# Value tiles across items, five subtractions on GpSimd, and a reordered start and seam in a text, image and joint encoder

## The diff under test

- The value projection goes by tiles of 128 rows, five a group, in items 1, 4, 5, 6 and 7; each of these items also has one norm or none on VectorE. VectorE adds the bias into a ring of three tiles, and DMA transfers copy each item's rows from there to its place in `v_tok`, one to three pieces an item.
- GpSimd subtracts the maxima of items 1, 4, 5, 6 and 7 (before: 1, 4, 6 and 7), and its bias addition behind the first norm comes one item later. The last two residual additions go from item 5 to item 6.
- On VectorE, the division of the weighted sums comes ahead of the keys; the scale of the keys moves into the mask constant.
- At the start, embedding rows are added tile by tile, the copies of the relative weights go first on VectorE, and the second layer's weights are loaded after the gathers.
- At the seam, the folding of the joint weights goes among the image tiles, the last three image tiles are done between the position scores of joint item 0, and only then does the joint loop begin, at step -1 instead of -3. The buffer for position scores is doubled.

```diff
+VALUE_AT = {1: (0, 2), 4: (0, 3), 5: (0, 4), 6: (1, 0), 7: (1, 1)}
-RESIDUAL_AT = {1: (0, 1), 4: (2,), 5: (3, 4)}
-POOL_SHIFT = (1, 4, 6, 7)
+RESIDUAL_AT = {1: (0, 1), 4: (2,), 6: (3, 4)}
+POOL_SHIFT = (1, 4, 5, 6, 7)
...
-PREP_TURNS = {1: 3, 3: 4}
+PREP_AT = {(1, 0): (0, 1), (1, 1): (2, 3), (1, 2): (4, 5)}
+EMBED_LAST = 18
...
-        steps = range(-3, B)
+        steps = range(-1, B)
...
+            for j in range(NTL):
+                sp.wait_ge(emb_in[j].sem, 48)
             load_layer(1)
...
+            def move_value(n):
+                s, i = n // G, n % G
+                need(sp, pv_ps, 0, n - RING + 1)
+                for j, p0, k, r0 in value_pieces(i):
+                    need(sp, v_sb, s, j + 1)
+                    sp.dma_start(v_tok[r0:r0 + k, n % RING, :, :].rearrange("p h e -> p (h e)"),
+                                 v_out[p0:p0 + k, (NTL * s + j) % 3, :, :].rearrange("p h e -> p (h e)")).then_inc(v_in[n % RING].sem, 16)
+
+            for t in range(-1, STEPS):
+                for i in range(G):
+                    if 0 <= G * t + i + 1 < G * STEPS:
+                        move_value(G * t + i + 1)
...
             def weighted(n):
 
-                pe.wait_ge(v_sb.sem, min(n + 3, G * STEPS))
+                value_moved(pe, n)
+                pe.wait_ge(v_sb.sem, valued_by[(n + 3) // G, (n + 3) % G])
...
-            def value(s, i):
-                l = s // GROUPS
-                cols = slice(i * TXT, (i + 1) * TXT)
-                need(pe, aT_sb, s, i - 2)
-                mm(bank[4][0:TXT, 0:D], hT[:, s % 2, 0, cols], wa[:, l % 2, A_V:A_V + D], start=True, stop=False)
-                mm(bank[4][0:TXT, 0:D], hT[:, s % 2, 1, cols], wa[:, l % 2, A_V + D:A_V + 2 * D],
-                   start=False, stop=True).then_inc(v_ps.sem, 1)
+            def value(s, j, n):
+                m, l = tile_rows(j), s // GROUPS
+                cols, out = slice(128 * j, 128 * j + m), bank[4][0:m, 0:D]
+                pe.wait_ge(wa_in[l % 2].sem, 16 * (l // 2 + 1))
+                pe.wait_ge(tr_sb.sem, 2 * transposed["h", s, j] + 2)
+                need(pe, aT_sb, 0, min(n - 2, G * STEPS))
+                need(pe, v_sb, s, j)
+                mm(out, hT[:, s % 2, 0, cols], wa[:, l % 2, A_V:A_V + D], start=True, stop=False)
+                mm(out, hT[:, s % 2, 1, cols], wa[:, l % 2, A_V + D:A_V + 2 * D], start=False, stop=True).then_inc(v_ps.sem, 1)
...
+            position_pair(0, 0)
+            embed_tile(EMBED_LAST)
+            position_pair(0, 1)
+            embed_tile(EMBED_LAST + 1)
...
+            for m in range(6):
+                dve.wait_ge(rel_ps.sem, m + 1)
+                V.tensor_copy(rel[:, m, :], bank[5 + m % 2][:, 0:NT]).then_inc(rel_ok.sem, 1)
+            embed_first(0)
+            embed_first(1)
             dve.wait_ge(consts_in.sem, 16)
             dve.wait_ge(mask_in.sem, 16)
...
                     if is_group(t):
                         mask_scores(t, i)
+                    if 0 <= n - 3 < G * STEPS:
+                        attend(n - 3)
                     if i == 1 and is_group(t):
                         keys(t, 1)
```

More of the change, by code:

```diff
@@ L213, in early_fusion @@
         rel_in_ok = sig("rel_in_ok", 16)
-        pos_row_in = sig("pos_row_in")
-        emb_in = [sig(f"emb_in{g}") for g in range(GROUPS)]
+        emb_in = [sig(f"emb_in{j}", 16) for j in range(NTL)]
         emb_done = sig("emb_done", 1)
         zeros_set = sig("zeros_set")
-        ext_one = sig("ext_one")
-        ext_scaled = sig("ext_scaled")
         ext_ready = sig("ext_ready")
+        EXT_ONE, EXT_SCALED, EXT_READY = 1, 2, 2 + GROUPS
         wa_in, wr_in = ([sig(f"{name}{p}", n) for p in range(2)] for name, n in (("wa_in", 16), ("wr_in", 64)))
@@ L226, in early_fusion @@
         last_ps, q_last_sb, k_last_sb = sig("last_ps", 2), sig("q_last_sb", 4), sig("k_last_sb", 4)
-        v_ps, v_sb = sig("v_ps", G), sig("v_sb", G)
+        v_ps, v_sb = sig("v_ps", NTL), sig("v_sb", NTL)
+        v_in = [sig(f"v_in{r}", 16) for r in range(RING)]
         s_ps, masked, biased, maxed, expd = (sig("s_ps", G), sig("masked", G), sig("biased", G), sig("maxed", G),
@@ L265, in early_fusion, with embedded @@
                         transposed[which, t + lag, j] = len(transposed)
+        valued_by, count = {}, 0
+        for t in range(-1, STEPS + 2):
+            for i in range(G):
+                valued_by[t, i] = count
+                count += i in VALUE_AT and is_group(t + VALUE_AT[i][0])
+        def embedded(s, j):
+            return j + 1 if s == 0 else NTL + s
         def turn_bank(which, j):
@@ L289, in early_fusion, with value_pieces, items_of, value_moved @@
         text_pieces = [sum(len(pieces(g * GT + 128 * j, tile_rows(j), TXT, IMG)) for j in range(NTL)) for g in range(GROUPS)]
+        def value_pieces(i):
+            out, at_ = [], i * TXT
+            while at_ < (i + 1) * TXT:
+                k = min(128 - at_ % 128, (i + 1) * TXT - at_)
+                out.append((at_ // 128, at_ % 128, k, at_ - i * TXT))
+                at_ += k
+            return out
+        v_pieces = [[0] for r in range(RING)]
+        for n in range(G * STEPS):
+            v_pieces[n % RING].append(v_pieces[n % RING][-1] + len(value_pieces(n % G)))
+        def items_of(k):
+            first, j = G * (k // NTL), k % NTL
+            return range(first + 128 * j // TXT, first + (128 * j + tile_rows(j) - 1) // TXT + 1)
+        def value_moved(engine, n):
+            engine.wait_ge(v_in[n % RING].sem, 16 * v_pieces[n % RING][n // RING + 1])
         def text_over(engine):
@@ L542, in write_left @@
                                      ).then_inc(left_written[q % 2].sem, 16)
+            def move_value(n):
[6 more added lines that the diff above has]
+            for t in range(-1, STEPS):
+                for i in range(G):
+                    if 0 <= G * t + i + 1 < G * STEPS:
+                        move_value(G * t + i + 1)
+                    for l in range(2, LAYERS):
+                        if (t, i) == (GROUPS * (l - 1) + 1, 5):
+                            need(sp, h_ok, GROUPS * (l - 1) - 1, NTL)
+                            load_layer(l)
+                    if i == 5 and t >= STEPS - 2:
+                        for j in range(NTL):
+                            store_text(t - STEPS + 2, j)
+            for j in range(NTL):
+                store_text(GROUPS - 2, j)
+            need(sp, v_ps, STEPS - 1, NTL)
+            sp.dma_start(prep[:, 0:P_W], w_prep).then_inc(prep_in.sem, 16)
+            for t in range(2):
+                for i in range(G):
+                    for e in EMBED_AT.get((t, i), ()):
+                        load_patches(e + PAT)
+                        if e >= 3:
+                            store_image(e - 3)
+                    if (t, i) in TILES_IN_AT:
+                        need(sp, s_ps, STEPS - 1, G)
+                        sp.wait_ge(h_stored[0].sem, 16 * text_pieces[0])
+                        for r in range(3):
+                            sp.wait_ge(e_out[r].sem, 16 * e_pieces[r][1])
+                    for k in TILES_IN_AT.get((t, i), ()):
+                        load_tile(k)
+                    if i in DOWN_AT and STEPS + t + DOWN_AT[i][0] == STEPS - 1:
+                        store_text(GROUPS - 1, DOWN_AT[i][1])
+            for e in range(EMBED_LAST - 3, EMBED_LAST):
+                store_image(e)
+            write_positions(0)
+            write_left(0)
+            for e in range(EMBED_LAST, ETL):
+                store_image(e)
             def read_positions(n):
@@ L559, in store_result @@
                 sp.dma_start(out_rows[first:first + rows_of(k), :], yj[0:rows_of(k), k % 3, :]).then_inc(y_out[k % 3].sem, 16)
+            need(sp, h_ok, STEPS - 1, NTL)
+            need(sp, gelu_ok, STEPS - 1, 12)
+            read_positions(0)
+            for r in range(3):
+                sp.wait_ge(e_out[r].sem, 16 * e_pieces[r][2])
+            for k in front_jobs(0):
+                load_tile(k)
             for u in steps:
+                if u == 1:
+                    text_over(sp)
                 for k in front_jobs(u + 2):
@@ L699, in _ @@
                         if t in (0, 1) and i < NTL:
+                            pool.wait_ge(emb_done.sem, embedded(1 + t, 0))
                             gather(2 + t, i)
+                    if (i - 1) % G in PROJECT_AT:
+                        lag, j = PROJECT_AT[(i - 1) % G]
+                        before = t + lag - (i == 0)
+                        if is_group(before):
+                            next_bias(before, j)
                     if i in PROJECT_AT:
@@ L715, in _ @@
                         embed_root(e)
+                    if (t - STEPS, i) == (1, 4):
+                        for e in range(EMBED_LAST, ETL):
+                            embed_root(e)
                     for k in FRONT_SCALE_AT.get((t - STEPS, i), ()):
@@ L862, in turned, with copy_positions, copy_left @@
```

(145 more changed lines are left out.)

246 lines of the change are left out of this document (92 added, 154 removed).

## The computation

```python
h = tok_emb[input_ids] + pos_emb[position_ids][None]
for i in range(5):
    q, k, v = split(h @ c_attn_w[i] + c_attn_b[i])          # 12 heads of 16
    w = (q @ k.T) * scale
    w = w * causal + -10000.0 * (1.0 - causal) + ext_mask
    a = softmax(w) @ v
    n = layernorm(h + a @ c_proj_w[i] + c_proj_b[i])
    h = layernorm(n + gelu(n @ c_fc_w[i] + c_fc_b[i]) @ mlp_proj_w[i] + mlp_proj_b[i])
image = layernorm(patches @ W.T + b)                        # with a class token
h = concatenate([image, h], axis=1)                         # 159 tokens
h = h + relative_attention(layernorm(h), position_embeds)   # 12 heads, shifted position scores
h = h + gelu(layernorm(h) @ in_weight.T + in_bias) @ out_weight.T
```

## Where the time went without the edit

| | |
|---|---|
| measured, median of 3 | 1957.17 us (1955.13 to 1958.56) |
| the profiled execution | 1956.59 us, span 1954.8 us |
| granted TensorE clock, mean | 0.981 |
| TensorE matmul busy | 1850.8 us, 95% |
| VectorE busy | 1501.3 us, 77% |
| ScalarE busy | 1336.1 us, 68% |
| GpSimd busy | 1302.3 us, 67% |

### Profiler output for the unedited kernel

How to read it: one execution, slowest core, us unless ns; L and a number is a source line. 1 busy time by engine, 2 the same in 40 slices (tenths; PEclk the granted TensorE clock), 3 DMA queues, 4 the chain that set the end, 5 groups by cost and what they waited for, 6 DMA issues and landing times. The chain is left out here.

```text
span 1954.8 us, 65819 instructions
## 1 busy us (share of the span) xinstructions
PE 1850.8 (95%) x24910; PEld 1386.4 (71%) x24910; DVE 1501.3 (77%) x3818; ACT 1336.1 (68%) x3002; POOL 1302.3 (67%) x1746
## 2 busy tenths in 40 slices
PE   5899999999999999999999999878899999999988
PEld 3677777777777777777777777754566666666666
DVE  3789988888988898988899888566756666666552
ACT  1377777777777778777777777227677677767762
POOL 4788778778787777877787777543645554554343
PEclk8799999999999999999999999989999999999999
DMA  7000000100001000010000000347655656465520
GB/s 240 10 12 2 2 3 2 55 2 3 2 3 56 2 2 2 2 56 2 2 3 2 9 12 10 101 139 201 181 152 141 165 154 167 128 178 146 146 59 19
DMA packets 99892, 125.63 MB, mean 64 GB/s; under 512 B 7373, under 2 KB 87515, under 8 KB 95185
## 3 DMA queue, kind: packets, MB, share of 16 engines
q1 hardware_dynamic: 98382, 118.96, 22.1%
q0 software_dynamic: 1200, 2.46, 0.4%
HBM read 66.88 MB, written 54.51 MB: 62 GB/s over the span
## 5 line engine op out<-in xcount | busy, mean ns | idle before, releaser
L614 POOL TENSOR_TENSOR sc_all<-sc_all,ext_all 77x924 f32<-77x924 f32 x160 | 316.9, 1981 | 39.2 <-DVE sc_all L1706 37.6
L854 ACT ACTIVATE pT<-bank 77x462 f32<-77x462 f32 x320 | 159.0, 546 | 167.5 <-PE bank L1065 166.8
L911 ACT ACTIVATE ej<-ej,mn 128x159 f32<-128x159 f32 x480 | 198.3, 419 | 47.8 <-DVE mn L1884 47.6
L1706 DVE TENSOR_TENSOR sc_all<-bank,cst 77x924 f32<-77x924 f32 x160 | 178.0, 1113 | 62.0 <-PE bank L1055 61.7
L1143 PE MATMUL bank<-wc,gel 128*128 128x192 f32 (+1 forms) x1200 | 216.8, 331 | 5.4 <-DVE qk_all L1763 3.3
L1143 PEld LDWEIGHTS bank<-wc,gel 128*128 128x128 f32 (+1 forms) x1200 | 196.8, 187 | 14.8 <-issue 10.4
L619 POOL TENSOR_TENSOR sc_all<-sc_all,mx 77x924 f32<-77x924 f32 x80 | 138.6, 1732 | 82.8 <-DVE mx L1711 82.7
L1711 DVE TENSOR_REDUCE mx<-sc_all 77x12 f32<-77x924 f32 x160 | 175.8, 1099 | 0.3 <-POOL sc_all L614 0.2
L1065 PE MATMUL bank<-cst,sc_all 77*77 77x77 f32 x1920 | 162.8, 235 | 9.0 <-DVE sc_all L1706 9.0
L1065 PEld LDWEIGHTS bank<-cst,sc_all 77*77 77x77 f32 x1920 | 158.2, 151 | 17.8 <-issue 11.0
L848 ACT ACTIVATE sc_all<-sc_all 77x924 f32<-77x924 f32 x160 | 156.0, 975 | 1.3
(11 more groups left out here) (187 smaller groups left out, 5065.0 us busy)
## 6 DMA issues: line engine op xcount, KB each, us to landing
pos_scratch<-pos_out SPq DMA_DIRECT2D x128, 285.0 KB, 4.4
pos_in<-pos_scratch SPq DMA_DIRECT2D x32, 954.0 KB, 5.4
pos_scratch<-pos_left SPq DMA_DIRECT2D x64, 142.5 KB, 3.2
pos_in<-pos_scratch SPq DMA_DIRECT2D x32, 238.5 KB, 6.3
row<-in_rows SPq DMA_DIRECT2D x5, 672.0 KB, 5.2
pat<-in_patches SPq DMA_DIRECT2D x21, 153.0 KB
qk_all<-h_in SPq DMA_DIRECT2D x32, 96.0 KB
out<-yj SPq DMA_DIRECT2D x32, 96.0 KB
```

The costliest lines, as they stand in the source:

```text
L614: nc.gpsimd.tensor_tensor(sc[:, k, :, :], sc[:, k, :, :], e.broadcast_to([TXT, NH, TXT]), ALU.add).then_inc(biased.sem, 1)
L854: nc.scalar.activation(pT[:, 6 * half:6 * half + 6, :].rearrange("p h k -> p (h k)"), bank[half][0:TXT, 0:6 * TXT], ACT.Identity).then_inc ...
L911: nc.scalar.activation(e, e, ACT.Exp, bias=mn[:, p, k:k + 1], scale=-1.0, accum_out=dn[:, p, k:k + 1]).then_inc(ex_ok.sem, 1)
L1706: V.tensor_tensor(dst, src, msk, ALU.mult).then_inc(masked.sem, 1)
```

## A guess before measuring

TensorE was taken to set the pace of the text's 20 groups and still to end last after the change. The sum was 1957 - 50 (text) - 5 (start) - 15 (seam) = 1887 us, range 1862 to 1922.

## Measured

The kernel now needs 1.4% less time.

| | before | after |
|---|---|---|
| measured, median of 4 | 1957.87 us (1955.13 to 1958.90) | 1930.43 us (1927.37 to 1930.75) |
| the profiled execution | 1956.59 us, span 1954.8 us | 1930.59 us, span 1928.8 us |
| granted TensorE clock, mean | 0.981 | 0.982 |
| TensorE matmul busy | 1850.8 us | 1812.8 us |
| VectorE busy | 1501.3 us | 1458.5 us |

The kernel is faster, at a ratio of 0.9859 (95% interval 0.9841 to 0.9876), but by 27 us where 70 were forecast: the time lies above the predicted range.

The account below looks back on a forecast made before the run.

Parts of the forecast that it names:

- Direction: Whole kernel: faster by over 0.2% at a chance of 0.93, within 0.2% at 0.03, slower at 0.04.
- start: Ahead of the text: relative-weight copies go first and embeddings come tile by tile, against a 4.70 us wait; 5 us off.
- The text: 20 text groups: five value tiles replace eight items, 3.05 us of TensorE time less a group; 50 of 61 us counted.
- The step that failed: Text group of 56 us: VectorE about 50.6 us of work, GpSimd about 48, so TensorE should still end last.
- The price: Text group: value matmuls cost 8.1 us, so three eighths, 3.05 us, go; 61 us of TensorE time over 20 groups.
- The seam: Behind the text: preparation and the first joint item's positions fill the image embedding's gaps; 15 us off.

## Afterwards

### Why the prediction was right in direction and wrong in size

- **Direction and start: right.** The kernel went from 1957.87 to 1930.43 us. I took 5 us for the start; the first mask of the text came 7.65 us earlier. In the trace after, the matmuls on the relative weights run without their wait of 4.70 us and end at 17.53 us instead of 23.99; no run undid this part alone.
- **The text: wrong, and this is the main cause.** I held that TensorE set the pace of the text, since its matmuls were busy for 294.40 of 300 us, so that three value projections fewer in each group of eight items would shorten it by nearly their 3.05 us; I counted 50 us in all. A group went from 59.37 to 58.27 us, and the text stage gave 20.8 us, which makes 29 of the 43 us that the forecast missed. The three items that lost their value projection (an item is one step of the pipeline, and a group has eight) are paced by VectorE. In one of them its instructions run without a listed wait from one mask of the scores to the next (7.67 us, of which 7.36 busy), and the down projection on TensorE cannot start before VectorE has done a mask, a division and the residual addition that frees its bank, 3.10 us into the item; from that start to the next mask it is 4.57 us more, together the same 7.67. Taking 0.71 us off TensorE moved that start only from 3.46 to 3.10; the rest turned into a wait for the residual addition (0.57 us in this item, where 0.21 had been), and over 600 us the down projection's idle time rose from 1.7 to 12.4 us.
- **Even of that gain, part is not TensorE's.** One of the three items gave 0.74 of their 1.32 us. VectorE had no gap in it before either; there its scaled subtraction went from 1.15 to 0.46 us, beside a bias addition to the scores on GpSimd that was now over earlier. My sum had no such term. No run undid that move alone, so how much of the group's gain the value projection brought is not shown.
- **Two runs show the limit.** With one matmul of 192 columns (0.32 us, about half of what was taken away) put into each of those three items, the kernel took 1929.60 us and a group 58.26: free. With no matmul removed, but VectorE's residual addition placed ahead of the division and its subtraction cut to one head of 12 in those items (eleven heads go unshifted), it took 1909.51 us and a group 57.34. The early addition alone gave 1939.61 us, for VectorE then waited for the attention's output projection (0.58 us in one item) and ran out of time; the lighter subtraction alone 1928.69, for the bank was still freed late. Both limits, VectorE's own row of work and the way through the bank that it frees, are about equally long, so only both together give time.
- **Where TensorE did bind.** The same extra matmul in three of the other items cost 0.33 us a group (1938.01 us), all of it in one item; the other two took it for nothing. Of six items filled this way TensorE paces one.
- **The step that failed** was to compare engines over a whole group: I put VectorE at 50.6 us in a group of 56 and so gave it slack. The amount was right (51.01 us busy in 58.27), but the slack lies in other items. The Trainium skill, page "Perfetto Trace Analysis", section "Identifying the Most-Contended Engine", says that matmul busy time is not a good measure of how close TensorE is to roofline. The trace agrees that it misleads: TensorE was busy for 292.37 of 300 us, and three more matmuls a group (4.14 us in the 300) fitted in for nothing. The same section takes the engine with the highest occupancy for the one to improve first. Leaving matmul time aside that is VectorE here, with 263.39 of the 300 us, and the runs agree for these three items; that TensorE sets the pace in another item, only the single steps show.
- **The price was too high as well.** I priced a value projection by the sum of its rows, 8.1 / 8 = 1.02 us. The rows overlap: from its start to that of the next matmul it was 0.71. By this, as an estimate, three would have been worth 2.1 us a group had TensorE set the pace throughout, some 43 us in 20 groups, not 61.
- **The seam: wrong.** I took 15 us for work moved into the image embedding's idle time. The first addition of joint position scores came 28.11 us earlier, where the last mask of the text had come 28.46 us earlier: the seam gave nothing. In the trace after, TensorE waits 7.95 us there for GpSimd, but with that wait moved to the next step the kernel took 1929.36 us, no better: VectorE stood 6.89 us for rows of the joint stage's input, as it had for 6.37 us with the wait in place, and added only behind their statistics. Why those rows come late was not tried by a run; in the trace they follow the position writes and the last image stores in the same queue.
- **What stays open.** The parts of the change to the text (the moved residual additions, the fifth subtraction on GpSimd, the later bias addition, the order of division and keys, the transfers of values) were not undone one by one, so the 0.22 us by which the other five items became longer is not split among them. Of the 1.9 us lost in the joint stage, 1.4 fall between the first additions of its last two items, where the granted clock was 0.66 from 1850 to 1860 us: 21.96 us after the change against 20.55 before. In the kernel with one matmul put into each of the three items, whose joint stage is the same, that stretch took 20.55 us as well, so it varies without a change to it; why is open. The other 0.5 us is not explained.

### What to carry to other kernels

In a software pipeline, price a change step by step: in the step that it touches, look for the engine whose instructions run without a gap and for the wait that a bank's release puts on the next engine, before busy shares of a long stretch are compared. Price a matmul by the distance from its start to the next start, not by its row's duration. A dummy instruction on the engine that is thought to bind is a cheap test: if it is free, taking one away from the same place is worth little too, and where two chains are equally long, each is worth nothing until the other is shortened as well.

### What the runs showed of the hardware

- An instruction on VectorE took over three times as long beside one on GpSimd. After the change, the scaled subtraction of a norm, 0.42 us elsewhere, took 1.53 us in item 7, beside a bias addition that GpSimd had begun before it and that ran until 780.56. The timeline after, VectorE and then GpSimd:

```profile
779.24 1.53 DVE L1863 SCALAR_TENSOR_TENSOR u<-r,mv,row 128x192 f32<-128x192 f32 x1
```

```profile
778.57 1.99 POOL L681 TENSOR_TENSOR sc_all<-sc_all,ext_all 77x924 f32<-77x924 f32 x1
```

VectorE's instruction ended at 780.77, 0.21 us behind GpSimd's. In the first item of a group it ended 0.22 us behind it before the change (748.30 and 748.08) and 0.21 after (727.76 and 727.55), and took 1.15 and 0.46 us. The Trainium skill, page "SBUF — State Buffer", section "SBUF: two separate sides", says that the port pair that VectorE and GpSimd share is a lock held for a whole instruction, also against VectorE operations with two inputs in SBUF when a GpSimd operation that reads SBUF has started first. The trace agrees with that in these three places; no run moved one of the two instructions alone to test it.
- The granted clock fell where TensorE had stood waiting. After the change it was 0.76 on average in the 20 us window below, at the seam, so part of it ran at the lower of the two levels (1.2 instead of 2.4 GHz). TensorE had waited 7.95 us just before 1282.04 and was busy for 11.66 us of the window.

```profile
1280.00:1300.00 20.00, 11.66 (x112) 5.35 (x116) 8.61 (x44) 10.09 (x38) 3.74 (x10) 0.76 0.79 228
```
